# Changing the layout of an activation in pieces through DRAM instead of from SBUF to SBUF

**Profiler page.** The page is one execution under the profiler, slowest core; times in us unless marked ns, Lnnn a source line. Parts: engine busy times, 40 slices in busy tenths (PEclk is TensorE's granted clock), DMA queues, the critical chain, the costliest instruction groups (busy, mean ns, idle before and its releaser), DMA issues.

```text
span 1397.6 us, 11587 instructions
## 1 busy us (share of the span) xinstructions
PE 793.9 (57%) x3134; PEld 409.6 (29%) x3134; DVE 1163.2 (83%) x1419; ACT 817.5 (58%) x649; POOL 486.9 (35%) x504
## 2 busy tenths in 40 slices
PE   0666049999136556555407650599991355555554
PEld 0322024444023333333203320244440233333332
DVE  5788189988889999999548880899888899989995
ACT  0442056437378998989304420564373799879984
POOL 3545034040054454545005440340400554535550
PEclk9998569999669999999757985699996799989998
DMA  7029900003243323332390399000032433373354
GB/s 284 0 34 118 119 0 0 0 0 138 86 133 89 111 88 101 91 98 79 80 203 0 43 118 110 0 0 1 0 138 86 134 98 101 98 195 97 101 128 121
DMA packets 17595, 119.69 MB, mean 86 GB/s; under 512 B 4896, under 2 KB 5152, under 8 KB 14752
## 3 DMA queue, kind: packets, MB, share of 16 engines
q1 hardware_dynamic: 7488, 67.32, 22.6%
q0 software_dynamic: 10080, 52.08, 12.8%
HBM read 61.97 MB, written 28.70 MB: 65 GB/s over the span
## 4 chain that ended last, share of the span: by engine, by line
DVE 33%; PE 25%; DMA 15%; issue 14%; ACT 6%; SPq 3%; POOL 2%; DVEq 1%; ACTq 0%; POOLq 0%
DVE work L377 11%; PE banks L1206 11%; DMA work<-factors,where 7%; PE banks L1164 7%; DMA act_a<-shared 7%; PE banks L1242 4%; DVE work L989 3%; DVE act_a L1096 3%; DVE work L1084 3%; PE banks L1219 3%; SPq L459 2%; DVE shared L976 2%; DVE shared L941 2%; DVE work L1088 2%; ACT shared L742 2%
## 5 line engine op out<-in xcount | busy, mean ns | idle before, releaser
L377 DVE SCALAR_TENSOR_TENSOR work<-work,weight,shared 128x2016 f32<-128x2016 f32 (+2 forms) x252 | 398.4, 1607 | 30.1 <-POOL work L606 21.6
L593 POOL DMA_INDIRECT work<-factors,where x126 | 259.8, 2062 | 401.0 <-DVE work L377 242.0
L766 ACT ACTIVATE work<-work 128x2016 int16<-128x2016 f32 x168 | 314.8, 1875 | 89.8 <-DVE work L377 89.8
L1242 PE MATMUL banks<-work,by_half 128*128 128x336 f16 x1008 | 187.9, 326 | 287.3 <-DVE work L1084 163.9
L989 DVE CUSTOM_DVE_ANT_1 work<-shared 128x4418 uint8<-128x4418 f32 (+2 forms) x56 | 265.0, 4787 | 0.1
L770 ACT ACTIVATE work<-work 128x2016 f16<-128x2016 int8 x112 | 210.9, 1883 | 3.6
L1242 PEld LDWEIGHTS banks<-work,by_half 128*128 128x128 f16 x1008 | 91.1, 102 | 378.7 <-DVE work L1084 196.9
L1242 PE MATMUL banks<-work,by 128*128 128x336 f16 x1008 | 183.0, 321 | 0.0
L1206 PE MATMUL banks<-shared,ident 128*128 128x470 f32 x240 | 112.8, 552 | 41.0 <-DVE shared L941 30.4
L822 DVE BATCH_NORM_STATS2 work<-shared x256 | 100.0, 457 | 29.1 <-DMA shared<-act_a 25.4
L1242 PEld LDWEIGHTS banks<-work,by 128*128 128x128 f16 x1008 | 103.5, 103 | 53.3
(11 more groups left out here) (165 smaller groups left out, 993.2 us busy)
## 6 DMA issues: line engine op xcount, KB each, us to landing
factors<-shared SPq DMA_DIRECT2D x8, 2352.0 KB, 6.9
act_a<-shared SPq DMA_DIRECT2D x32, 576.0 KB, 33.7
shared<-in_x_dram SPq DMA_DIRECT2D x2, 4608.0 KB, 18.8
shared<-act_a SPq DMA_DIRECT2D x16, 576.0 KB, 10.8
out_dram<-act_a SPq DMA_DIRECT2D x6, 1008.0 KB, 11.4
work<-factors,where POOLq DMA_INDIRECT x126, 5.0
out_dram<-act_a SPq DMA_DIRECT2D x2, 912.0 KB, 16.4
out_dram<-act_a SPq DMA_DIRECT2D x2, 336.0 KB, 4.0
```

Of the source, the lines that this page charges most:

```text
L377: eng.scalar_tensor_tensor(out=pt[:, m % NBUF, k0:k1 + 1, :], in0=wins, scalar=weight[:, j:j + 1], in1=f, op0=ALU.mult, op1=ALU.mult).then ...
L593: pool.indirect_dma_start(nb[:, n % NSLOT, at:at + size], None, kept[L].rearrange("p (e o) -> (p e) o", o=1), IndirectOffsetOnAxis(where[: ...
L766: act.activation(first.bitcast(I16), pt[:, m % NBUF].rearrange("p k e -> p (k e)"), ACT.Copy, bias=-0.5, scale=2.0).then_inc(s_q, 1)
L1242: ins = pe.matmul(banks[:, 2 * c + h, 0:HB], lhs[:, :], part.bitcast(F16)[:, at:at + HB], start=(K * ki + k == 0 and lhs is by_half), stop ...
```

**Old kernel.**

| what | before |
|---|---|
| median of 3 runs | 1397.95 us |
| profiled execution, its own time | 1399.41 us |
| profiled execution, span | 1397.6 us |
| VectorE busy | 1163.2 us (83%) |
| TensorE busy | 793.9 us (57%) |
| ScalarE busy | 817.5 us (58%) |
| GpSimd busy | 486.9 us (35%) |
| DMA moved | 119.69 MB, 86 GB/s over the span |
| granted TensorE clock, mean | 0.872 |

**Task.**

```python
def _L0_conv_ref(x, offsets, tumor_center, kernel_w, kernel_b):   # _L2_conv_ref is the same
    kern = jnp.einsum('bchw,fc->bfhw', x, kernel_w) + kernel_b[None, :, None, None]
    kern = kern.reshape(B, O, K, H, W)                             # K = 7
    return jnp.einsum('bchw,bokhw->bohw', x, kern)

def _L1_conv_ref(feature):                                         # _L3_conv_ref is the same
    G = 16; K = 3; Cg = C // G; Hm, Wm = (H - K + 1, W - K + 1); L = Hm * Wm
    slices = [feature[:, :, ki:ki + Hm, kj:kj + Wm] for ki in range(K) for kj in range(K)]
    motif = jnp.stack(slices, axis=2).reshape(B, G, Cg * 9, L).reshape(B, G, 9, Cg, L)
    gram = jnp.einsum('bgjcl,bgjdl->bgjcd', motif, motif)
    sq = jnp.einsum('bgjcl,bgjcl->bgjc', motif, motif)
    d2 = sq[..., :, None] + sq[..., None, :] - 2.0 * gram
    d2 = jnp.where(jnp.eye(Cg, dtype=bool), jnp.inf, d2)
    nn_idx = jnp.argmin(d2, axis=-1)
    u_max = jnp.max(nn_idx, axis=-1)
    c_max = jnp.sum(nn_idx == u_max[..., None], axis=-1).astype(feature.dtype)
    motif_nn = jnp.take_along_axis(motif, u_max[..., None, None], axis=3)
    term = jnp.floor(motif * motif_nn * c_max[..., None, None] / Cg)
    out_ser = motif * batch_mask + term                            # batch_mask is 0 for image 0, else 1
    # the nine taps are added back at their places (fold)
    for k in range(9):
        out = out.at[:, :, :, k // 3:k // 3 + Hm, k % 3:k % 3 + Wm].add(ser2[:, :, :, k])

def _gn(v, G=32, eps=1e-05):       # groups lie along the last axis: columns g*3 .. g*3+2 over all rows and channels of it
    B_, H_, W_, C_ = v.shape
    g = v.reshape(B_, H_, W_, G, C_ // G)
    m = jnp.mean(g, axis=(1, 2, 4), keepdims=True)
    s = jnp.var(g, axis=(1, 2, 4), keepdims=True)
    return ((g - m) / jnp.sqrt(s + eps)).reshape(v.shape)

# x: (4, 64, 96, 96) float32
x = x + _L0_conv_ref(_gn(x), ...)
x = x + _L1_conv_ref(_gn(x))
x = x + _L2_conv_ref(_gn(x), ...)
x = x + _L3_conv_ref(_gn(x))
```

**Change tried.** Two DRAM tensors `middle` (one for each layer) and one `between` are new. To the group layout: `xc` of pair 0 is written whole to `middle`, that of pair 1 in three parts (after 10, 14 and 18 of its 18 pieces), each by a plain write of 128 partitions; SyncE waits for the write to land and reads the rows back into `act_a`, one or two reads for each part. The rows that both halves hold come with the reads, so the two matmuls, the two copies and their matrix go. Back to the channel layout: the first layer's result is stored to `between` by the same stores as the last layer's to `out`, after chunks 3 and 6 and at the end. Once the second store has landed and the products of the first six chunks are made, the rows of `xc` that fall on factor rows already used are read (`EARLY`, 160 of 192 rows); the others (`LATE`) after the last stores have landed.

```diff
@@
 
 
 
-def build(nc, x, weights, biases, kept, out):
+PARTS_OUT = [((NCR, 0, H * W, ((0, 0, FA), (1, 0, FA))),),
+             ((10, 0, 10 * CE, ((0, 0, FA),)),
+              (14, 10 * CE, 14 * CE, ((1, 0, 14 * CE - WR * W),)),
+              (NCR, 14 * CE, H * W, ((1, 14 * CE - WR * W, FA),)))]
+READS_A = sum(len(part[3]) for parts in PARTS_OUT for part in parts)
+EARLY = [((0, 42), (49, 89)), ((2, 42), (51, 89))]
+LATE = [((42, 49), (89, 96)), ((0, 2), (42, 51), (89, 96))]
+READS_C = [len(EARLY[n]) + len(LATE[n]) for n in range(NPAIR)]
+
+
+def build(nc, x, weights, biases, kept, middle, between, out):
     LAYERS = len(weights)
     with ExitStack() as ctx:
         def sb(name, shape, dt=F32):
@@
             n = last - first
             return first + n * k // len(REST), first + n * (k + 1) // len(REST)
 
-        def to_group(half, pair, c):
-            return act_a[half * 64 + pair:half * 64 + 64:NPAIR, c * FA:(c + 1) * FA]
-
         @block.sync
         def _(sp):
-            rows_out = out.rearrange("(n i) (g c) h w -> n (i g) c (h w)", n=NPAIR, c=CG)
-
-            def store(half, first, last):
+            def by_group(images):
+
+                return images.rearrange("(n i) (g c) h w -> n (i g) c (h w)", n=NPAIR, c=CG)
+
+            def by_channel(images):
+
+                return images.rearrange("(n i) c h w -> n (i c) (h w)", n=NPAIR)
+
+            def in_group(half, n):
+
+                return act_a[64 * half + n:64 * half + 64:NPAIR, :].rearrange("p (c e) -> p c e", c=CG)
+
+            def store(images, half, first, last):
 
                 at = half * WR
                 for n in range(NPAIR):
-                    sp.dma_start(rows_out[n, :, :, (at + first) * W:(at + last) * W],
-                                 act_a[64 * half + n:64 * half + 64:NPAIR, :].rearrange("p (c e) -> p c e", c=CG)
-                                 [:, :, first * W:last * W]).then_inc(s_out, 16)
+                    sp.dma_start(by_group(images)[n, :, :, (at + first) * W:(at + last) * W],
+                                 in_group(half, n)[:, :, first * W:last * W]).then_inc(s_out, 16)
+                stores[0] += NPAIR
 
             def load(n):
                 sp.dma_start(xc[:, n, :], x.rearrange("(n i) c h w -> n (i c) (h w)", n=NPAIR)[n]).then_inc(s_x[n], 16)
 
+            stores, written = [0], [0]
             load(0)
             for L in range(LAYERS):
                 for n in range(2):
@@
             for L in range(LAYERS):
 
                 for n in range(NPAIR):
-                    for half in range(HALVES):
-                        done = OWN * W // CE if n and half == 0 else NCR
+                    for done, first, last, reads in PARTS_OUT[n]:
                         sp.wait_ge(s_add, CRED_ADD + CONVS * L + NCR * n + done)
-                        for c in range(CG):
-                            sp.dma_start(to_group(half, n, c)[:, half * W:half * W + OWN * W],
-                                         xc[c:P:CG, n, half * OWN * W:(half + 1) * OWN * W]).then_inc(s_toa, 16)
-
+                        sp.dma_start(by_channel(middle[L])[n, :, first:last], xc[:, n, first:last]).then_inc(s_mid, 16)
+                        written[0] += 1
+                        sp.wait_ge(s_mid, 16 * written[0])
+                        for half, start, end in reads:
+                            at = half * WR * W
+                            sp.dma_start(in_group(half, n)[:, :, start:end],
+                                         by_group(middle[L])[n, :, :, at + start:at + end]).then_inc(s_toa, 16)
                 for c in range(CG):
                     sp.wait_ge(s_clamp, CG * L + c + 1)
                     sp.dma_start(kept[L][:, c * FA:(c + 1) * FA], shared[:, c * FA:(c + 1) * FA]).then_inc(s_kept[c], 16)
@@
                 chunks = CRED_XADD + CG * NCH * L
                 sp.wait_ge(s_xadd, chunks + CG)
                 sp.dma_start(seam[0:64, :, :], xa[64:128, :, 0, :]).then_inc(s_seam, 16)
+                to = out if L + 1 == LAYERS else between
                 done = 0
-                if L + 1 == LAYERS:
-
-                    for t in OUT_AFTER:
-                        sp.wait_ge(s_xadd, chunks + CG * (t + 1))
-                        store(0, done, CH * (t + 1))
-                        store(1, max(done, K - 1), CH * (t + 1))
-                        done = CH * (t + 1)
+                for t in OUT_AFTER:
+                    sp.wait_ge(s_xadd, chunks + CG * (t + 1))
+                    store(to, 0, done, CH * (t + 1))
+                    store(to, 1, max(done, K - 1), CH * (t + 1))
+                    done = CH * (t + 1)
+
+                def fetch(n, parts):
+
+                    for first, last in parts:
+                        sp.dma_start(xc[:, n, first * W:last * W], by_channel(between)[n, :, first * W:last * W])\
+                            .then_inc(s_toc[n], 16)
+
+                if L + 1 < LAYERS:
+                    sp.wait_ge(s_out, 16 * stores[0])
+                    for c in range(CG):
+                        sp.wait_ge(s_kept[c], 16 * (L + 1))
+                    sp.wait_ge(s_p, CRED_P + NG * (NCH * (L + 1) - 1))
+                    for n in range(NPAIR):
+                        fetch(n, EARLY[n])
                 sp.wait_ge(s_xadd, chunks + CG * NCH)
                 sp.dma_start(seam[64:128, :, :], xa[0:64, :, RA - 1, :]).then_inc(s_seam, 16)
+                store(to, 1, done, RA)
+                store(to, 0, done, OWN - 1)
+                sp.wait_ge(s_fix, 2 * (L + 1))
+                store(to, 0, OWN - 1, OWN)
+                store(to, 1, 1, K - 1)
+                sp.wait_ge(s_out, 16 * stores[0])
                 if L + 1 < LAYERS:
-                    sp.wait_ge(s_fix, 2 * (L + 1))
                     for n in range(NPAIR):
-                        for half in range(HALVES):
-                            for c in range(CG):
-                                sp.dma_start(xc[c:P:CG, n, half * OWN * W:(half + 1) * OWN * W],
-                                             to_group(half, n, c)[:, half * W:half * W + OWN * W])\
-                                    .then_inc(s_toc[n], 16)
-                else:
-                    store(1, done, RA)
-                    sp.wait_ge(s_fix, 2 * (L + 1))
-                    store(0, done, OWN)
-                    store(1, 1, K - 1)
-            sp.wait_ge(s_out, 16 * NPAIR * (2 * len(OUT_AFTER) + 3))
+                        fetch(n, LATE[n])
 
         @block.gpsimd
         def _(pool):
@@
                             norm_c(1, *portion(SHARE_C[1][1], GN, k))
                         add(n, 0, r)
                 pool.wait_ge(s_ab, 3 * (L + 1))
-                pool.wait_ge(s_toa, 16 * 2 * NPAIR * CG * (L + 1))
-                pool.wait_ge(s_share, 2 * (L + 1))
+                pool.wait_ge(s_toa, 16 * READS_A * (L + 1))
                 norm(range(SHARE_A[1], GN), image_group, mean_a, rstd_a, s_f)
 
                 pool.wait_ge(s_f, GN * (L + 1))
@@
                             norm(1, *portion(*SHARE_C[1], k))
                         copy_sums(at, r)
                 sd(4 * L + 3)
-                for n, (part, r) in enumerate(((slice(0, 64), RA - 1), (slice(64, 128), 0))):
-                    act.wait_ge(s_other, 2 * L + n + 1)
-                    act.activation(xa[part, :, r, :], banks[part, n, 0:CG * W].rearrange("p (c w) -> p c w", c=CG),
-                                   ACT.Copy).then_inc(s_share, 1)
                 act.wait_ge(s_ab, 3 * (L + 1))
-                act.wait_ge(s_share, 2 * (L + 1))
+                act.wait_ge(s_toa, 16 * READS_A * (L + 1))
                 share(range(*SHARE_A), image_group, less_a, rstd_a, s_f)
                 act.wait_ge(s_f, GN * (L + 1))
 
@@
                 dve.wait_ge(s_ab, 3 * (L + 1))
 
 
-                dve.wait_ge(s_toa, 16 * 2 * NPAIR * CG * (L + 1))
-                dve.wait_ge(s_share, 2 * (L + 1))
+                dve.wait_ge(s_toa, 16 * READS_A * (L + 1))
                 for g in range(SHARE_A[0]):
                     to, rows = image_group(g)
                     dve.tensor_scalar(to, rows, mean_a[:, g:g + 1], rstd_a[:, g:g + 1],
@@
                                         start=(pair == 0), stop=(pair == NPAIR - 1))
                 ins.then_inc(s_gs, 1)
 
-                pe.wait_ge(s_t, CRED_T + CONVS * (L + 1))
-                pe.wait_ge(s_toa, 16 * 2 * NPAIR * CG * (L + 1))
-                for to, r in ((0, 1), (1, OWN - 1)):
-                    pe.matmul(banks[:, to, 0:CG * W].rearrange("p (c w) -> p c w", c=CG), other_half[:, :],
-                              xa[:, :, r, :], start=True, stop=True).then_inc(s_other, 1)
-
                 pe.wait_ge(s_f, GN * (L + 1))
                 for k in range(APARTS):
                     n, part = divmod(k, PARTS)
@@
         arrays[f"in_{name}_dram"] = a
         ap[name] = nc.dram_tensor(f"in_{name}_dram", a.shape, mybir.dt.from_np(a.dtype), kind="ExternalInput").ap()
```

(20 more changed lines are left out.)

**Effect.** Run time went down by 1.5%.

| what | before | after |
|---|---|---|
| median | 1398.51 us (4 runs) | 1376.56 us (4 runs, 1374.60 to 1379.26) |
| ratio | | 0.9849, 95% interval 0.9833 to 0.9864 |
| profiled execution, its own time | 1399.41 us | 1379.26 us |
| profiled execution, span | 1397.6 us | 1377.5 us |
| DMA moved | 119.69 MB | 148.40 MB |

The change makes the kernel 22 us faster, where 53 us were forecast. Cutting both spans at the same instructions shows where they differ. The last add is taken by the start of the statistics behind it, and a cut at a normalisation is its first instruction on VectorE.

The account below looks back on a forecast made before the run. Three stretches were taken as bound by layout transfers. From 1398 us, 56 saved on the way to the group layout and 3 lost on the way back gave 1345 us, range 1322 to 1374.

Parts of the forecast that it names:

- forecast to save 56 us: Way to the group layout, both layers: normalisation starts sooner after its statistics, 28 us saved in each, 56 in all.
- What bounds the kernel there: Change to the group layout: VectorE idles 34.1 us behind ready statistics for the transfer; ceiling of 34 us saved each.
- 19 MB at 300 GB/s is 63 us, so it ends 23 us after the last add: Way to the group layout: about 19 MB at 300 GB/s takes 63 us, ending some 23 us after the last add.
- the head start: Way to the group layout: the transfer counts from the end of pair 0, some 40 us before the last add.
- 6 us after its statistics: Group normalisation, each layer: statistics ready 18.5 us after the last add, normalising starts about 6 us later.
- The way back, 12 us saved and 15 lost beside the gathers, "costs 3 us": Change back to the channel layout: 36 to 40 us instead of 50; stores and reads beside gathers lose 15; net 3 lost.
- the statistics of pair 0: Way back: about 18 us of seam, last stores, wait and late reads, then these statistics, unhidden, 15 to 19 us.
- The way to a slower kernel: Reads scattering into 32 partitions at 112 GB/s: 19 MB need 170 us, kernel 1558 us; chance of slower 0.07.

**Why the prediction was wrong.**

The kernel took 1376.56 us, 22 us less than before, and the forecast was 1345 us (1322 to 1374). The direction was right, and the gain was under half of the 53 us forecast. **The main cause of the gain:** VectorE waits less for layout transfers. Doing only the way to the group layout through DRAM gave 1386.4 us, so this way is worth 12 us and the way back 10 us. **The main cause of the shortfall:** the way to the group layout was forecast to save 56 us and saved 12. It is held up by its order of issue and by reads of which each fills only one half of SBUF's partitions, at 207 GB/s; with the writes issued first and pair 0's reads spread over both halves the kernel took 1342.5 us.

- **What bounds the kernel there: right.** VectorE had its statistics ready and idled 32.2 and 34.1 us in the two layers for the transfer. No more than that could be saved there, as the forecast said.

- **"19 MB at 300 GB/s is 63 us, so it ends 23 us after the last add": this step failed.** The transfer took 81 us in the first layer, from the issue of the first write at 94.2 us to the landing of the last read at 175.4, and ended 46 us after the last add, 23 us later than forecast. The average rate was 235 GB/s and not 300, which makes 18 us of it. The other 4.5 us are the head start: pair 0 was complete 35.5 us before the last add, not 40. The 81 us are three terms, not one:
  - Writes from 128 partitions: 9.4 MB at 442 GB/s, 21 us. The forecast was too pessimistic here.
  - Reads: 9.6 MB at 207 GB/s, 47 us. Each fills 32 partitions of one half (every second one of 0 to 63 or 64 to 127). With the same source and size but destinations spread over 0 to 127 (every fourth partition), the same two reads ran at 433 GB/s and the kernel took 1355.9 us instead of 1376.6, though only pair 0's reads were moved and its values were thereby put in wrong places. Eight smaller reads in place of two, into the same halves, gave 216 GB/s and 1374.2 us. The Trainium skill, "SBUF — State Buffer", Door 1: The DMA port swizzle, says that partitions 0 to 63 reach only 8 of the 16 ports that DMA uses, as 0 to 31 do, for some 218 GB/s against 436 for all. By that rule, the trace agrees: 207 and 433 GB/s.
  - The rest, 81 - 21 - 47 = 13 us: round trips with a drained queue, in which the DMA engines stood idle (12 us by their busy share of 0.85). SyncE waited for each write before it issued the next one. Each write stood in the queue behind the reads ahead of it, so that wait was long: the write of 2.6 MB landed after 25.2 us. Issuing the three writes of pair 1 as their pieces were ready, with a semaphore each and the reads behind them, gave 1361.2 us, 15.4 us less, with not a byte changed; the transfer took 73 us, of which the engines were idle for 5.

- **VectorE starts to normalise "6 us after its statistics": mis-sized.** It was 27.6 us and 26.4 us. (The forecast's own terms, 23 less 18.5, give 4.5.) With the writes first and pair 0's reads over both halves it was 9.6 and 9.8 us, and the kernel took 1342.5 us. That this is near the forecast is in part luck: the two waits were 22.6 and 24.3 us shorter than before the change, 47 us where 56 were forecast, and the way back more than made up the difference by giving 10 us where it was to cost 3. What remains may be that pair 1's reads still go one half at a time (187 GB/s from 141 to 157 us in that kernel); that was not tried.

- **The way back, 12 us saved and 15 lost beside the gathers, "costs 3 us": wrong in sign.** It gives 10 us (1386.4 without it, 1376.6 with it). The mechanism held and its sizes were off: from the last addition of the chunks to the channel normalisation it takes 32.3 us in place of 50.4, so 18.1 us are saved where 12 were forecast. Up to the statistics of pair 0 it was 16.3 us (18 forecast), and with them 16.0 (15 to 19). The early reads (160 of 192 rows, before the last chunk ends) go into all 128 partitions, ran at 400 GB/s from 672 to 687 us, and spilled over the chunk's end by only some 5 us: the small DMA of the seam rows, queued behind them, kept VectorE waiting for 7.2 us in place of 2.4. The price in the chunks was 9.6 us, not 15. The stores of the first layer's result run beside the gathers, and VectorE waited 10.6 us for gathered factors in two places, as beside the stores of the last layer before the change (10.8); with the old way back these waits are gone. That the reads add nothing was read from the trace (they are issued 3 us after the last gather) and not tried by itself.

- **The way to a slower kernel** supposed reads into 32 partitions at 112 GB/s, the rate of the old copies. They ran at 207, and the kernel was not slower. The worry pointed at the right term. These reads should have had a rate of their own in the sum, between the 112 GB/s of the worry and the 300 of the forecast.

**What to carry to other kernels.**

Cost a relay through DRAM piece by piece: rate of the write, rate of the read, and one landing for each link that SyncE waits for; a single average rate hides all three. Before SyncE is made to wait for a landing, let it issue everything that is already free to go, with a semaphore for each piece, since a wait on one piece holds back all that stands behind it in the program, and a large read ahead in the queue holds back the small write that the next step needs. Look at which partitions a transfer touches and not only how many: if a layout puts one unit of transfer into one half of the partitions, a DMA engine row of 9s can still mean half the rate.

**What the runs showed of the hardware.**

- The same two reads of 2352 KB into 32 partitions ran at 207 GB/s when these were every second partition of one half of SBUF, and at 433 GB/s when they were every fourth partition of all, 16 in each half, with the DMA engines shown full in both.
- Eight reads of 588 KB into the two halves in turn, issued one behind the other in one queue, didn't add up: 216 GB/s.
- DMAs whose source pattern began with a dimension of size 2 kept 0.13 of the 16 engines busy (two of them) and ran at 56 GB/s; the kernel took 1508.8 us. That was not expected.
- Copies from SBUF to SBUF into the group layout, the kernel before, moved 124 GB/s from 112 to 118 us with the engines full; the relay through DRAM moves every byte twice, and VectorE still started to normalise 46 us after the last add in place of 50 (first layer).
